# A fused attention and deformable-convolution kernel: the last chunk's nine taps in groups of 3, 3, 1, 1, 1 in place of 2, 2, 2, 2, 1

### What does this kernel compute?

```python
# first layer: non-local attention with a batch norm, over x of 4 x 128 x 48 x 48
a = softmax(einsum('bcn,bcm->bnm', theta_x, phi_x)); y = einsum('bnm,bcm->bcn', a, g_x)
x = batchnorm_train(conv1x1(y, Ww, bw), gamma, beta) + x
# second layer: modulated deformable 3x3 convolution (KK = 9 taps)
om = conv3x3(x, w_off, b_off)                       # 18 offsets and 9 masks a pixel
py, px = grid + tap + om[:, :18]; mask = sigmoid(om[:, 18:])
cols = bilinear_gather(x, py, px) * mask            # four corners, weighted and added
out = einsum('bckhw,ock->bohw', cols, w)            # 128 channels x 9 taps -> 128
out = relu((out + b) * inv + (beta - running_mean * inv))
```

### Which lines change?

Only the list of groups of the last chunk changes. The ninth tap stays a group of its own, taps 0 to 2 and 3 to 5 become groups, and taps 6 and 7 become groups of one. The rule that gives one tap of a group to ScalarE applies only to groups of more than one tap, so ScalarE weights one tap in each of the first two groups and none behind them (four taps before, two after). The number of groups, of semaphores and of gathers, and the order of the gathers, stay.

```diff
 GROUPS = ((0, 4), (4, 8), (8, KK))
-LAST_GROUPS = ((0, 2), (2, 4), (4, 6), (6, 8), (8, KK))
+LAST_GROUPS = ((0, 3), (3, 6), (6, 7), (7, 8), (8, KK))
 TAP_GROUPS = [(n, i, k0, k1) for n in range(CHUNKS)
               for i, (k0, k1) in enumerate(GROUPS if n < CHUNKS - 1 else LAST_GROUPS)]
```

### Where does the old version spend its time?

One profiled execution on the slowest core, in us unless ns is written; L12 is line 12 of the kernel. 1 busy time (PEld: TensorE's weight loads), 2 busy tenths in 40 slices (PEclk: granted clock), 3 DMA queues, 4 the chain that ended last, 5 costly groups with the idle time before them and its releaser, 6 DMA issues.

```text
span 345.0 us, 4916 instructions; the slowest of 8 cores (339.3 to 345.0 us)
## 1 busy us (share of the span) xinstructions
PE 260.4 (75%) x1521; PEld 212.6 (62%) x1521; DVE 271.9 (79%) x580; ACT 188.6 (55%) x473; POOL 182.0 (53%) x183
## 2 busy tenths in 40 slices
PE   2969999999999999999999998951212741318465
PEld 1557988999898998889998875341111321104344
DVE  0679999899998999999998567779995665746864
ACT  1458799877898768868887552020222242222353
POOL 4353257432475322334343023787878787778770
PEclk9999999999999999999999999975555785556988
DMA  7384010000100001000000054656555556555561
GB/s 191 120 245 157 2 36 0 0 3 2 36 0 2 0 3 35 2 0 2 1 3 0 2 198 149 179 152 191 159 167 166 174 156 200 164 172 167 167 211 55
DMA packets 10193, 31.64 MB, mean 92 GB/s; under 512 B 1735, under 2 KB 2680, under 8 KB 10168
## 3 DMA queue, kind: packets, MB, share of 16 engines
q0 software_dynamic: 6480, 21.24, 21.0%
q1 hardware_dynamic: 3688, 10.10, 9.7%
HBM read 27.02 MB, written 3.13 MB: 87 GB/s over the span
## 4 chain that ended last, share of the span: by engine, by line
PE 45%; POOL 25%; DVE 10%; issue 10%; ACT 5%; DMA 4%; POOLq 0%; SPq 0%; DVEq 0%; ACTq 0%
POOL patch L1243 25%; PE ps L532 15%; PE ps L473 9%; PE ps L465 9%; DVE e_lo L980 2%; PE ps L402 2%; DMA x_own<-in_x 2%; PE ps L415 2%; PE ps L590 2%; DVE nmax L962 2%; PE ps L417 1%; PE ps L416 1%; ACT e_sb L760 1%; PE ps L445 1%; DMA patch<-patch_table,idx 1%
## 5 line engine op out<-in xcount | busy, mean ns | idle before, releaser
L1243 POOL DMA_INDIRECT patch<-patch_table,idx x81 | 100.2, 1237 | 33.6 <-issue 24.4
L1198 POOL TENSOR_SCALAR a_sb<-e_sb,rden 128x640 f32<-128x640 f32 x72 | 57.7, 802 | 93.4 <-DVE rden L970 93.3
L772 ACT ACTIVATE e_hi<-ps 128x256 fp32r<-128x256 f32 (+1 forms) x144 | 60.3, 437 | 24.9 <-PE ps L473 21.4
L980 DVE TENSOR_TENSOR e_lo<-ps,e_hi 128x256 fp32r<-128x256 f32 (+1 forms) x144 | 65.7, 481 | 6.4 <-ACT e_hi L772 4.5
L640 PE MATMUL ps<-w,samp 128*128 128x128 f32 x81 | 21.7, 393 | 61.5 <-DVE samp L1165 60.4
L473 PE MATMUL ps<-w,a_sb 128*128 128x128 f32 x360 | 67.3, 273 | 0.5 <-DVE e_lo L980 0.4
L1152 DVE TENSOR_TENSOR patch<-patch,wts 128x512 f32<-128x512 f32 (+2 forms) x29 | 39.2, 1352 | 26.4 <-DMA patch<-patch_table,idx 26.2
L640 PEld LDWEIGHTS ps<-w,samp 128*128 128x128 f32 x81 | 13.1, 193 | 71.0 <-DVE samp L1165 67.5
L760 ACT ACTIVATE e_sb<-ps,nmax 128x576 f32<-128x576 f32 x72 | 53.1, 738 | 5.7 <-DVE nmax L962 5.5
L843 ACT ACTIVATE patch<-patch,wts 128x128 f32<-128x128 f32 x64 | 20.4, 390 | 65.4 <-DMA patch<-patch_table,idx 65.4
L465 PE MATMUL ps<-phi,theta 128*128 128x288 f32 x288 | 52.9, 306 | 3.3 <-DMA phi<-phi 2.2
(11 more groups left out here) (101 smaller groups left out, 372.6 us busy)
## 6 DMA issues: line engine op xcount, KB each, us to landing
x_rest<-in_x SPq DMA_DIRECT2D x6, 576.0 KB, 8.5
patch<-patch_table,idx POOLq DMA_INDIRECT x81, 3.7
phi<-phi SPq DMA_DIRECT2D x4, 288.0 KB, 3.0
patch_table<-stage SPq DMA_DIRECT2D x3, 384.0 KB, 2.5
patch_table<-stage SPq DMA_DIRECT2D x2, 512.0 KB, 2.7
x_own<-in_x SPq DMA_DIRECT2D x1, 576.0 KB, 7.5
wd<-in_w_conv SPq DMA_DIRECT2D x1, 576.0 KB, 9.7
x_own<-in_x SPq DMA_DIRECT2D x1, 384.0 KB, 6.0
```

What stands on the lines that cost most here:

```text
L772: act.activation(e_hi[:, u % 2, k0:k1, span], ps[:, turned_bank(n, part), 0:(k1 - k0) * CH].rearrange("p (k n) -> p k n", n=CH), ACT.Copy) ...
L980: dve.tensor_tensor(e_lo[:, u % 2, k0:k1, span], ps[:, turned_bank(n, part), 0:(k1 - k0) * CH].rearrange("p (k n) -> p k n", n=CH), e_hi[: ...
L1198: pool.tensor_scalar(a_sb[:, n % 4, :].rearrange("p (h m) -> p h m", h=2), with_twin(e_sb[:, n % 4, :]), rden[:, n % 4:n % 4 + 1], 0.0, AL ...
L1243: pool.indirect_dma_start(patch[:, n % NCH, k].rearrange("p j o -> p (j o)"), None, patches, bass.IndirectOffsetOnAxis(ap=idx[:, n * KK + ...
```

### How long did it take before?

| what | value |
|---|---|
| time, median of 3 runs | 347.74 us (346.44 to 348.78) |
| the profiled execution's own time | 346.83 us |
| its span on the slowest core (core 6) | 345.0 us |
| spans of the eight cores | 339.3 to 345.0 us |
| PE busy | 260.4 us (75%) |
| DVE busy | 271.9 us (79%) |
| ACT busy | 188.6 us (55%) |
| POOL (GpSimd) busy | 182.0 us (53%) |
| share of the chain that ended last: PE, POOL, DVE | 45%, 25%, 10% |

### Did it help?

The edit hardly moved the run time (+0.38%).

The changed kernel took 348.88 us in the median of 20 runs (346.31 to 358.92), the kernel before 347.19 us in as many runs. The ratio is 1.0038, with a 95% interval of 1.0020 to 1.0057: slower by 1.3 us, clear of the measurement's noise and within 1%. The forecast was 348.6 us.

A forecast was written before the change was run, and what follows sets the result against it. It took the kernel's end as bound first by the gathers, then by DVE's remaining work after they land. DVE ending 0.96 us later gave 347.7 + 0.9 = 348.6 us, range 347.1 to 350.0.

The forecast's parts named there:

- The groups of three end no earlier: Last chunk: taps 3 to 5 start at tap 5's landing, 334.6 us, as taps 4 and 5 did before.
- the first group is free: Last chunk, taps 0 to 2: about 3 us of DVE, finished before tap 5 lands, so it costs nothing.
- taps 3 to 5 in 2.95 us: DVE after tap 5's landing: multiplies fill the ACT wait, then sides 0.96 and samples 0.56, to about 337.55 us.
- a round of 1.55 us for each of taps 6, 7 and 8: DVE at the chunk's end: three single-tap rounds of 1.55 us plus 0.03 gaps replace 2.42 + 1.55, ending at 342.26.
- The tail behind VectorE: After DVE's last work: transpose, copy, one tap's matmuls, activation and store stay as they were, no change in time.
- one tap fewer to add: PE just before the tail: has one tap fewer to add, counted as nothing.

### Why the forecast of the time was right and one of its steps wrong

**The main cause of the measured loss of 1.3 us (1.0038 times, 1.0020 to 1.0057) is TensorE's last work of the chunk: 30 matmul passes are queued behind the samples of the group that ends with tap 5, where there were 20, part of them run while its clock is at half, and the last activation comes 0.6 us later behind VectorE's last sample than it did, in the mean of the cores; on the slowest core 1.3 us.** With 12 of the 30 passes left out, this tail, from VectorE's last sample to the last activation, fell back from 1.95 us in the mean to 1.34 on every core, and the kernel took 0.9988 times the time before (0.9955 to 1.0021). With VectorE's work cut by 0.8 us instead, nothing was gained, 1.0046 (1.0012 to 1.0081), as the tail grew to 2.82 us. In the mean span of the eight cores the first of these kernels lay 0.6 us over the kernel before (0.0 to 1.2) and the second 1.6 us (1.2 to 2.0). VectorE's own stretch grew too, by 0.9 us in the median, but to shorten it returns nothing while TensorE is behind it.

Point by point:

- *The groups of three end no earlier, since tap 5's landing holds them, and the first group is free.* Right for VectorE. The multiply of taps 3 to 5 starts with ACT at the landing (333.80 on core 6) after a wait of 1.64 us for the gather. For TensorE the first group was not free: it stood idle for 3.46 us before that group's transposes.
- *VectorE: taps 3 to 5 in 2.95 us, then a round of 1.55 us for each of taps 6, 7 and 8, in place of 2.42 us for taps 6 and 7 together and 1.55 for tap 8; in sum it ends 0.96 us later.* Right in its mechanism, sized too high on the core that it was worked out for (core 6, the slowest): the group took 2.82 and a round 1.46, since the next multiply starts some 0.1 us before the addition ahead of it ends. On core 6 VectorE's stretch grew from 6.69 to 7.28 us, 0.6 us; in the median of the cores it grew by 0.9. The Trainium skill, "VectorE: DVE Perf Modes", section "The TRN2 errata — SBUF-src ops pay a fixed extra latency per instruction", gives (N + 151) / 0.96 ns for an f32 addition of two tensors: an estimate by it is 291, 424 and 957 ns for 128, 256 and 768 elements. The trace agrees, with 292, 426 and 958.
- *The tail behind VectorE (transpose, copy, one tap's matmuls, the activation, the store) stays, and TensorE's part just before it, one tap fewer to add, counts as nothing.* This is the step that failed. I looked at the number of taps added last (one fewer) and not at what was queued behind tap 5's group: 30 passes in place of 20 (two a tap in f32). Since TensorE waits for whole groups, bigger early groups push its work to the end, and the output sum of the chunk before, tied to the same groups, moves with it. The interval from VectorE's end to the last activation was 1.34 us on all cores before, and 1.33 to 2.67 after.
- *The clock, which the forecast did not speak of.* With bigger groups the waits come before the late work: on core 6 TensorE waited 2.17 us just ahead of 335.28, after a longer wait for the first group, and the granted clock was 0.50 (1.2 GHz) from 332 to 340. Before the change it was back at 1.00 (2.4 GHz) from 338. The first twelve passes behind tap 5's group took 2.77 us at the half clock. With extra matmuls put into the waits they took 1.50, and the tail was 1.33 to 1.34 us on six of eight cores. In the kernel before, the same extra matmuls left the tail at 1.34 or 1.35 us and the time at 1.0009 (0.9983 to 1.0035), and ten late passes added to it, which ran at the full clock, left six of eight cores at 1.33 to 1.43 us. The half clock alone does not do it either: with the 12 passes left out it was at 0.50 from 336 to 340 us on core 0, and the tail was 1.34, and before the change one core was at 0.50 from 332 to 338 us with the same tail. It takes both, the passes and the clock. The Trainium skill, "TensorE: Matmul & The Clock Gate", section "HAM oscillation — how this bites in real kernels", has the same pattern: short bursts of matmuls with waits for transfers between them start each time at the lower clock. The trace agrees: the first six passes behind the wait of 2.17 us took 1.65 us, at the half clock.

So 348.6 us came close to 348.88 in part by luck. The sum started from 347.7, the median of three runs, where twenty gave 347.19, and it added 0.9 us where the ratio says 1.3. And it gave the whole loss to VectorE: a VectorE term that was too large on the slowest core stood in for a TensorE term that was missing.

What stays open: how much VectorE's longer stretch costs by itself. With TensorE relieved of 12 passes, VectorE still took 7.28 us in place of 6.39; the slowest core showed no loss over the kernel before (0.9988), the mean span one of 0.6 us (0.0 to 1.2). And with groups of 3, 3, 2 and 1 taps the sum of VectorE's stretch and the tail was 1.2 to 1.4 us longer than before the change, but the slowest core showed no loss (0.9998, 0.9963 to 1.0032) and the mean span one of 0.7 us (0.1 to 1.2). The two intervals, read from one execution, do not account for the time of that kernel. Gathers land at other times on each core and in each run. The order of TensorE's work was not changed with all of it kept, and ten more passes at the half clock were not tried in the kernel before.

### What carries over to other kernels?

When a group of work that one engine hands to the next gets larger, count what the receiving engine has queued behind the hand-over that ends last, along with everything tied to the same group index, and not only the last item. Where that engine is TensorE, price the queue at the clock that its rows show after the wait that the larger group makes. That VectorE's work was cut by 0.8 us and the tail behind it grew by 0.9 was the quickest sign that another engine set the end.

### What did the runs show of the hardware beyond that?

- Filling TensorE's waits with matmuls into an unused bank held the granted clock at 1.00 through 334 to 340 us on a core where it had been 0.50, and brought 12 passes from 2.77 to 1.50 us. On one of eight cores TensorE paused in the middle of the extra matmuls, for up to 1.7 us and with no wait that the profile shows, and the tail there was 3.57 us, 2.2 us longer than on most cores.
- ACT sometimes waits for something that the trace calls "remote": 4.25 us on core 1 after the change, where VectorE's stretch from the multiply of taps 3 to 5 to the last sample took 9.18 us in place of 7.28, and 3.27 and 3.93 us on two cores with the ten late passes. Which cores it falls on changes from profile to profile, and in the stretch looked at the kernel before has it too, with 0.83 and 0.82 us on core 7. No run here shows its cause.
